# Grouping the whole-array matmuls of the row attention loops once a chunk, with two score banks

## The chip, the cores and the metric

One core of a Trainium2 chip runs the whole kernel: TensorE (PE; its weight loads are shown as PEld), VectorE (DVE), ScalarE (ACT), GpSimd (POOL) and the DMA queue of SyncE (SP). The metric is device time in microseconds (us), the median of several executions.

## The reference

The kernel computes a decoder of four layers on x of 2 batches x 256 tokens x 128 channels. Each layer adds a gated cross attention and a gated feed-forward part:

```
x = x + tanh(g_xattn[i]) * xattn_i(layernorm(x), context)
x = x + tanh(g_ffn[i]) * ffn_i(layernorm(x))
```

The change touches three attentions with 16 heads. In layer 1 there are two with heads of 32: one of the 256 tokens over themselves, and one of the tokens over the 512 rows of the context. In layer 2 there is one with heads of 64 over the context. Each is

```
a = softmax(einsum('bhsd,bhtd->bhst', q, k) * D ** (-0.5))
o = einsum('bhst,bhtd->bhsd', a, v)
```

and in the first of them the probabilities after the softmax are multiplied by a mask that keeps the later keys only (key index above query index), while the sums of the softmax are taken over all keys.

## The kernel before

`row_attention` (line 748) does all three. The text calls its three calls self (heads of 32, 256 keys, `later_only`), cross (heads of 32, 512 keys) and wide (heads of 64, 512 keys). A chunk is one batch and one group of R heads whose rows fill the 128 rows of TensorE: R is 4 with heads of 32 and 2 with heads of 64. A chunk has `n_steps` steps: 4 in self, 8 in cross, 4 in wide; there are 8, 8 and 16 chunks.

A step `("SU", s)` issues, on TensorE, the scores of step s by query (`scores_by_query`, into banks 0 to 2 in turn), and the scores by key of the step that lies `behind` = n_steps + 2 steps back (`scores_by_key`, into banks 3 to 5). The matmuls use the rows of one head only, so two heads (the two of wide, two of the four of self and cross) run beside each other on different row tiles. From the first kind DVE takes the row maximum (L964); before the bank is written again TensorE waits for that reduction (L810). The maximum, as two bf16 parts (L971, L972), is turned by TensorE (T, `turn_shift`, L852) and copied by ScalarE (L940); a matmul with ones then brings it into the bank of the scores by key (L827). ScalarE takes the exponential of these (L946) into one of `ring` buffers. GpSimd multiplies, in self alone, two of their blocks by the mask (L918), and adds up the blocks of a head over the key tiles (`fold`, L928, L930). V (`weigh_values`) multiplies values and probabilities into bank 6, columns 0 to 255; W (`sum_over_keys`) multiplies the folds by ones into columns 256 to 511 of the same bank. E copies the bank to SBUF (L952), N takes the reciprocal of the sums on DVE and multiplies (L977, L978).

T, V and W use all 128 rows of the array. The order in which all engines meet these pieces is one list, `events`: after the first step of a chunk stand T of the chunk before and W and E of the one three back, and after the middle step V of the chunk two back and N of the one three back. In self V also waits for the masks of its chunk:

```
if later_only:
    pe.wait_ge(masked_ready.sem, masked_ready.at(R * (v + 1)))
```

Ahead of the first T only scores by query are there, and after every third of these steps three matmuls with ones on bank 6 keep the array busy (`keep_busy`, L898).

## Time and profile before

| | |
|---|---|
| median of 3 executions | 995.46 us (992.65 to 998.05) |
| the profiled execution | 996.65 us, its span 994.8 us |
| mean granted TensorE clock | 0.938 of full |
| PE busy | 843.2 us, 85% of the span, 6194 matmuls |
| DVE busy | 565.2 us, 57% |
| ACT busy | 426.9 us, 43% |
| POOL busy | 222.9 us, 22% |

The shares are means over stages with different limits, so they say little about the three loops. A matmul's end is modelled, so a busy PE need not be at its peak, and starts are the safer readings. In brackets behind a row stands how long the engine was idle before it, and which engine's work ended that; "issue" means that the profile shows nothing it waited for.

### The profile page before, as it was taken

To read this page: it belongs to the slowest core of one execution; us is meant where nothing else is said; L and a number is where in the kernel's file an instruction comes from. 1 tells how busy PE (TensorE), PEld (TensorE's weight loads), DVE (VectorE), ACT (ScalarE), POOL (GpSimd) and SP (SyncE) were. 2 spreads that over 40 slices of the span, in tenths; PEclk is the share of its full clock that TensorE was granted. 3 is DMA by queue.
4 is the path that set the end of the run, shared out by engine and by line. 5 is a ranking of instruction groups with operands and counts; after the bars stand their busy time and mean duration, and the time that the engine had idled before them with its cause. 6 is when DMAs were issued, how large, how long until landed. Compare 5 with 4: busy or idle time off the path is not lost. (4 is left out here: it accounts for less than half of the span.)

```text
span 994.8 us, 16236 instructions
## 1 busy us (share of the span) xinstructions
PE 843.2 (85%) x6194; PEld 498.4 (50%) x6194; DVE 565.2 (57%) x1251; ACT 426.9 (43%) x650; POOL 222.9 (22%) x291
## 2 busy tenths in 40 slices
PE   5897994857796699967998999998797996899898
PEld 2563442343564356643346366665444674244576
DVE  4695875755783478735422667774375214585412
ACT  4352773432442245624531444442355442377342
POOL 5200000000672059930000056656100400000000
PEclk9898997878876899989999999999999998999899
DMA  5740004023000000004002200000240300600000
GB/s 155 200 87 1 1 1 159 1 79 133 1 1 0 1 1 1 2 1 113 17 1 103 103 1 1 2 1 1 64 112 1 75 24 1 237 2 1 1 1 12
DMA packets 10349, 42.34 MB, mean 43 GB/s; under 512 B 2040, under 2 KB 6008, under 8 KB 8904
## 3 DMA queue, kind: packets, MB, share of 16 engines
q1 hardware_dynamic: 9968, 40.12, 13.2%
q10 hardware_dynamic: 304, 1.18, 0.4%
q8 instruction: 50, 0.82, 0.3%
q14 instruction: 27, 0.22, 0.1%
HBM read 37.10 MB, written 4.19 MB: 42 GB/s over the span
## 5 line engine op out<-in xcount | busy, mean ns | idle before, releaser
L294 PE MATMUL ps<-arena 32*128 32x256 f32 (+4 forms) x1472 | 249.7, 405 | 5.1 <-PEq L105 3.2
L294 PEld LDWEIGHTS ps<-arena 32*128 32x128 f32 (+2 forms) x1472 | 159.2, 165 | 53.7 <-DVE negmax L707 18.4
L707 DVE TENSOR_REDUCE negmax<-ps 128x1 f32<-128x512 f32 (+1 forms) x192 | 126.1, 687 | 41.5 <-PE ps L294 39.1
L964 DVE TENSOR_REDUCE negmax<-ps 128x1 f32<-128x512 f32 (+1 forms) x160 | 104.3, 685 | 48.8 <-PE ps L294 48.3
L294 PE MATMUL ps<-onesb 128*128 128x512 bf16 x226 | 77.2, 454 | 58.8 <-PEq L105 51.7
L946 ACT ACTIVATE probs<-ps 128x512 f32<-128x512 f32 x140 | 79.6, 597 | 106.8 <-PE ps L294 106.2
L690 ACT ACTIVATE probs<-ps 128x1024 f32<-128x1024 f32 x96 | 97.6, 1019 | 37.9 <-PE ps L294 37.4
L294 PE MATMUL ps<-xnT,weights_odd 128*128 128x512 f32 x160 | 73.8, 593 | 0.0
L977 DVE RECIPROCAL out_sb<-out_sb 128x256 f32<-128x256 f32 x32 | 55.8, 1744 | 27.3 <-ACT out_sb L952 27.3
L1694 ACT ACTIVATE probs<-ps,weights_odd 128x512 f32<-128x512 f32 x64 | 44.0, 687 | 58.7 <-PE ps L294 58.6
L294 PEld LDWEIGHTS ps<-onesb 128*128 128x128 bf16 x226 | 21.8, 109 | 94.3 <-issue 71.5
L1738 DVE SCALAR_TENSOR_TENSOR yT<-ps,prob,yT 128x128 f32<-128x128 f32 x64 | 22.5, 351 | 76.4 <-PE ps L294 76.4
L294 PE MATMUL ps<-shiftT,onesb 32*128 32x512 bf16 (+1 forms) x160 | 58.0, 396 | 7.8 <-ACT shiftT L940 7.7
L648 PE MATMUL ps<-probs,big_v 128*32 128x256 f32 x768 | 61.4, 391 | 2.5 <-ACT probs L690 2.0
L294 PEld LDWEIGHTS ps<-weights_odd,probs 128*128 128x128 f32 x512 | 59.2, 192 | 6.0 <-issue 5.7
L294 PE MATMUL ps<-weights_odd,probs 128*128 128x128 f32 x512 | 59.6, 275 | 0.0
L683 ACT COPY arena<-ps 2x1024 bf16<-2x1024 bf16 x32 | 32.0, 1000 | 60.3 <-PE ps L620 59.6
L319 ACT ACT_TABLE_LOAD x12 | 15.4, 1283 | 87.2 <-PEq L105 87.2
L930 POOL TENSOR_TENSOR arena<-probs 128x256 f32<-128x256 f32 x52 | 38.0, 743 | 52.6 <-ACT probs L946 52.6
L930 POOL TENSOR_TENSOR x<-probs 128x256 f32<-128x256 f32 x32 | 23.7, 743 | 115.4 <-ACT probs L946 113.5
L294 PEld LDWEIGHTS ps<-xnT,weights_odd 128*128 128x128 f32 x160 | 29.5, 191 | 24.3 <-issue 23.9
L918 POOL TENSOR_TENSOR arena<-probs,consts 128x256 f32<-128x256 f32 x32 | 20.6, 644 | 88.1 <-ACT probs L946 87.9
(266 smaller groups left out, 1248.9 us busy)
## 6 DMA issues: line engine op xcount, KB each, us to landing
weights_odd<-in_w_L1f SPq DMA_DIRECT2D x1, 5120.0 KB, 15.1
weights_odd<-in_w_L2f SPq DMA_DIRECT2D x1, 4954.0 KB, 15.6
weights_odd<-in_w_L3f SPq DMA_DIRECT2D x1, 4180.0 KB, 14.5
weights_even<-in_w_L1x SPq DMA_DIRECT2D x1, 3594.0 KB, 12.2
arena<-q_scratch SPq DMA_DIRECT2D x24, 96.0 KB
arena<-context_q_scratch SPq DMA_DIRECT2D x24, 96.0 KB
context_k_scratch<-yT SPq DMA_DIRECT2D x4, 384.0 KB, 3.8
weights_even<-in_w_L2x SPq DMA_DIRECT2D x1, 1056.0 KB, 8.0
```

The lines of the kernel that those rows point to most:

```text
L294: return nc.tensor.matmul(out, lhsT, rhs, start=start, stop=stop, skip_group_check=skip)
L648: last = nc.tensor.matmul(ps[at:at + SLOT, 6, 0:S], st.value(b, kt, h0 + j), probs3[:, u % 3, half(j)], start=kt == 0, stop=kt == nkt - 1, ...
L683: nc.scalar.copy(st.q[0:2, h0:h0 + R, b * S:(b + 1) * S], turned.rearrange("p (j q) -> p j q", q=S)).then_inc(*shift_ready.up())
L690: nc.scalar.activation(probs3[:, n % 3, :], ps[:, i:i + 2, :].rearrange("p a q -> p (a q)"), ACT.Exp, scale=scale).then_inc(*probs_ready.up())
L707: nc.vector.tensor_reduce(negmax[:, chunk % 2, t, j:j + per_bank], ps[:, n % 2, :].rearrange("p (a k) -> p a k", k=Lk), AX, MAX, negate=Tr ...
L918: nc.gpsimd.tensor_tensor(masked[:, u % ring, :, :], diagonal, keep, MUL) \
L930: nc.gpsimd.tensor_tensor(total_, first, second, ADD).then_inc(*folded.up())
L946: nc.scalar.activation(prob(u), ps[:, 3 + u % 3, :], ACT.Exp, scale=scale) \
L964: nc.vector.tensor_reduce(into, scores, AX, MAX, negate=True).then_inc(*reduced.up())
L977: chain(dve, dve_step, nc.vector.reciprocal(sums, sums))
L1694: nc.scalar.activation(hT[:, e % 2, f, :], ps[:, f, :], ACT.Relu, bias=w("b1")[:, n:n + 1]) \
L1738: nc.vector.scalar_tensor_tensor(acc[:, t, :], ps[:, 4 + t, 0:P], prob8[:, t, e:e + 1], acc[:, t, :], MUL, ADD).then_inc(*dve_freed.up())
```

## The change

T, W and V stand together, once a chunk, after its first step, and so do E and N: V of the chunk two back moves from the middle step to that place, behind W of the chunk three back. W writes bank 2 and no longer shares V's bank, and the scores by query keep banks 0 and 1. The copy to SBUF becomes two of 256 columns: E, after V, and F, after W. V waits for E of the chunk before, W for F of the chunk before, and N for both.

```diff
--- before.py
+++ after.py
@@ -181,6 +181,7 @@
         probs_used = signal("probs_used")
         folded = signal("probs_folded")
         summed = signal("sums_ready")
+        sums_copied = signal("sums_copied")
         out_copied = signal("out_copied")
         out_turned = signal("out_turned")
         out_done = signal("out_normalised")
@@ -778,15 +779,17 @@
                 return chunk, i // R, (i + R // 2 + behind) % R
 
             events = []
-            for s in range(total + 3 * n_steps):
+            for s in range(total + 2 * n_steps):
                 if s < total or 0 <= s - behind < total:
                     events.append(("SU", s))
                 n, i = divmod(s - 1, n_steps)
                 if i == 0:
                     events += [("T", n - 1)] * (0 <= n - 1 < len(chunks))
-                    events += [("W", n - 3), ("E", n - 3)] * (0 <= n - 3 < len(chunks))
-                if i == n_steps // 2:
-                    events += [("V", n - 2)] * (0 <= n - 2 < len(chunks)) + [("N", n - 3)] * (0 <= n - 3 < len(chunks))
+                    events += [("W", n - 3), ("F", n - 3)] * (0 <= n - 3 < len(chunks))
+                    events += [("V", n - 2), ("E", n - 2)] * (0 <= n - 2 < len(chunks))
+                    events += [("N", n - 3)] * (0 <= n - 3 < len(chunks))
+            last = len(chunks) - 1
+            events += [("W", last), ("F", last), ("N", last)]
 
             def half(n, w=S):
                 return slice(n * w, (n + 1) * w)
@@ -806,12 +809,12 @@
                         chunk, r, j = s_step(s)
                         b, g = chunks[chunk]
                         rows = slice(RT * j, RT * j + D)
-                        if s >= 3:
-                            pe.wait_ge(reduced.sem, reduced.at(s - 2))
+                        if s >= 2:
+                            pe.wait_ge(reduced.sem, reduced.at(s - 1))
                         if rounds == 2:
                             q0 = b * S + r * P
-                            return [(ps[:, s % 3, 0:Lk], qT[rows, g, q0:q0 + P], kT[g][rows, b * Lk:(b + 1) * Lk])]
-                        return [(ps[:, s % 3, half(t)], qT[rows, g, b * S + t * P:b * S + (t + 1) * P],
+                            return [(ps[:, s % 2, 0:Lk], qT[rows, g, q0:q0 + P], kT[g][rows, b * Lk:(b + 1) * Lk])]
+                        return [(ps[:, s % 2, half(t)], qT[rows, g, b * S + t * P:b * S + (t + 1) * P],
                                  kT[g][rows, b * Lk:(b + 1) * Lk]) for t in range(2)]
 
                     def scores_by_key(u):
@@ -877,18 +880,20 @@
                                         weigh(num[:, 0:P], value(b, 1, g * R + j), prob(steps[j])[:, S:S + P],
                                               slot * j, False, False)
                                     last = weigh(num[:, k * P:(k + 1) * P], value(b, k, g * R + j),
-                                                 masked[:, steps[j] % ring, k, :], slot * j, k == 0, False)
+                                                 masked[:, steps[j] % ring, k, :], slot * j, k == 0, k == 1)
                         for k in range(0 if later_only else 2):
                             for j in range(R):
                                 last = weigh(ps[slot * j:slot * j + slot, 6, 0:S], value(b, 2 * r + k, g * R + j),
                                              prob(steps[j])[:, half(k)], slot * j, r == 0 and k == 0,
-                                             final and k == 1 and D == 8)
+                                             final and k == 1)
                         return last
 
                     def sum_over_keys(n):
+                        if n >= 1:
+                            pe.wait_ge(sums_copied.sem, sums_copied.at(n))
                         pe.wait_ge(folded.sem, folded.at(n_steps * (n + 1)))
                         for at in range(0, P, SLOT):
-                            last = weigh(ps[at:at + SLOT, 6, S:2 * S], ones[:, :], fold(n, at // slot), at, False, True)
+                            last = weigh(ps[at:at + SLOT, 2, 0:S], ones[:, :], fold(n, at // slot), at, True, True)
                         last.then_inc(*summed.up())
 
                     for kind, n in events:
@@ -946,10 +951,13 @@
                             nc.scalar.activation(prob(u), ps[:, 3 + u % 3, :], ACT.Exp, scale=scale) \
                                 .then_inc(*probs_ready.up())
                         elif kind == "E":
-                            act.wait_ge(summed.sem, summed.at(n + 1))
+                            act.wait_ge(probs_used.sem, probs_used.at(n + 1))
                             if n >= 2:
                                 act.wait_ge(out_done.sem, out_done.at(n - 1))
-                            nc.scalar.copy(out_sb[:, n % 2, :], ps[:, 6, :]).then_inc(*out_copied.up())
+                            nc.scalar.copy(out_sb[:, n % 2, 0:S], ps[:, 6, 0:S]).then_inc(*out_copied.up())
+                        elif kind == "F":
+                            act.wait_ge(summed.sem, summed.at(n + 1))
+                            nc.scalar.copy(out_sb[:, n % 2, S:2 * S], ps[:, 2, 0:S]).then_inc(*sums_copied.up())
 
                 @block.vector
                 def _(dve):
@@ -960,7 +968,7 @@
                             chunk, r, j = s_step(n)
                             dve.wait_ge(scores_ready.sem, scores_ready.at(n + 1))
                             into = negmax[:, chunk % 2, r:r + 1, j] if rounds == 2 else negmax[:, chunk % 2, :, j]
-                            scores = ps[:, n % 3, 0:Lk] if rounds == 2 else ps[:, n % 3, :].rearrange("p (t k) -> p t k", t=2)
+                            scores = ps[:, n % 2, 0:Lk] if rounds == 2 else ps[:, n % 2, :].rearrange("p (t k) -> p t k", t=2)
                             nc.vector.tensor_reduce(into, scores, AX, MAX, negate=True).then_inc(*reduced.up())
                             if n % n_steps == n_steps - 1:
                                 hi, lo = (row_parts[:, chunk % 2, :, x_:x_ + RT * (R - 1) + 1:RT] for x_ in range(2))
@@ -974,6 +982,7 @@
                             b, g = chunks[n]
                             out, sums = out_sb[:, n % 2, 0:S], out_sb[:, n % 2, S:2 * S]
                             dve.wait_ge(out_copied.sem, out_copied.at(n + 1))
+                            dve.wait_ge(sums_copied.sem, sums_copied.at(n + 1))
                             chain(dve, dve_step, nc.vector.reciprocal(sums, sums))
                             nc.vector.tensor_tensor(outT(g)[:, b * S:(b + 1) * S], out, sums, MUL).then_inc(*out_done.up())
 
```

TensorE's order in self around one boundary, before: T (two transposes, `constb,row_parts`), W (`arena,ones`), two steps (each a matmul of `shiftT,onesb` and four of scores), then V (`arena,big_v` and `probs,big_v`, of which the first two rows stand here).

```order
L852 MATMUL ps<-constb,row_parts 128x128 [waits shift_ready,shift_parts_ready]
L852 MATMUL ps<-constb,row_parts 128x128
L856 MATMUL ps<-arena,ones 32x256 [waits probs_folded]
L856 MATMUL ps<-arena,ones 32x256 x3
L294 MATMUL ps<-shiftT,onesb 128x512 [waits probs_ready,shift_ready]
L294 MATMUL ps<-arena 128x256 [waits scores_reduced]
L294 MATMUL ps<-arena 128x256 x3
L294 MATMUL ps<-shiftT,onesb 128x512 [waits probs_ready]
L294 MATMUL ps<-arena 128x256 [waits scores_reduced]
L294 MATMUL ps<-arena 128x256 x3
L856 MATMUL ps<-arena,big_v 32x128 [waits masked_ready,probs_ready,out_copied]
L856 MATMUL ps<-arena,big_v 32x128 x3
```

And with the change; the two rows of V are again its first.

```order
L295 MATMUL ps<-shiftT,onesb 128x512 [waits probs_ready]
L295 MATMUL ps<-arena 128x256 [waits scores_reduced]
L295 MATMUL ps<-arena 128x256 x3
L855 MATMUL ps<-constb,row_parts 128x128 [waits shift_ready,shift_parts_ready]
L855 MATMUL ps<-constb,row_parts 128x128
L859 MATMUL ps<-arena,ones 32x256 [waits probs_folded]
L859 MATMUL ps<-arena,ones 32x256 x3
L859 MATMUL ps<-arena,big_v 32x128 [waits masked_ready,probs_ready,out_copied]
L859 MATMUL ps<-arena,big_v 32x128 x3
```

V, with its waits for masks, probabilities and the copy of bank 6, now stands right behind W. The two steps that stood between them stand after V, so four steps run from one boundary to the next, and the last of them carries the last scores by key that V needs.

DVE's order in wide, a little over one chunk, before: the reductions, the two parts of the maximum, the reciprocal and the multiplication of N.

```order
L964 TENSOR_REDUCE negmax<-ps 128x1 [waits scores_ready] x4
L971 CAST row_parts<-negmax 128x4 [waits shift_turned,scores_reduced]
L972 TENSOR_TENSOR row_parts<-negmax,row_parts 128x4 [waits dve_step]
L977 RECIPROCAL out_sb<-out_sb 128x256 [waits out_copied]
L978 TENSOR_TENSOR y<-out_sb 128x256 [waits dve_step]
L964 TENSOR_REDUCE negmax<-ps 128x1 [waits scores_ready] x4
L971 CAST row_parts<-negmax 128x4 [waits shift_turned,scores_reduced]
```

With the change:

```order
L972 TENSOR_REDUCE negmax<-ps 128x1 [waits scores_ready] x2
L986 RECIPROCAL out_sb<-out_sb 128x256 [waits sums_copied,out_copied]
L987 TENSOR_TENSOR y<-out_sb 128x256 [waits dve_step]
L972 TENSOR_REDUCE negmax<-ps 128x1 [waits scores_ready] x2
L979 CAST row_parts<-negmax 128x4 [waits shift_turned,scores_reduced]
L980 TENSOR_TENSOR row_parts<-negmax,row_parts 128x4 [waits dve_step]
L972 TENSOR_REDUCE negmax<-ps 128x1 [waits scores_ready] x2
L986 RECIPROCAL out_sb<-out_sb 128x256 [waits sums_copied,out_copied]
```

N moved from behind the chunk's fourth reduction to behind its second, and waits for both copies; two reductions and the parts of the maximum, which T waits for, stand behind it.

## Rows read from the trace of the kernel before

**Rows 1.** Busy PE, PEld, DVE, ACT, POOL, granted clock: self, cross, a cross chunk.

```profile
244.00:312.00 68.00, 55.93 (x570) 35.62 (x571) 48.64 (x64) 25.72 (x49) 41.62 (x64) 0.77 0.00 1
348.00:436.00 88.00, 79.85 (x798) 51.28 (x799) 63.57 (x97) 42.74 (x81) 68.85 (x96) 0.99 0.01 2
...
372.09:381.19 9.10, 9.01 (x99) 6.20 (x99) 7.96 (x13) 5.19 (x10) 8.64 (x13) 1.00 0.00 0
```

**Rows 2.** Timeline, wide, one chunk, TensorE (start us, busy us, engine, line, operands).

```profile
641.09 0.28 PE L852 MATMUL ps<-constb,row_parts 128*128 128x128 bf16 x2
...
641.31 0.64 PE L856 MATMUL ps<-x,ones 128*32 128x256 f32 x8
...
642.11 0.39 PE L294 MATMUL ps<-shiftT,onesb 64*128 64x512 bf16 x1 [0.16 <-ACT shiftT L940]
...
643.07 0.38 PE L294 MATMUL ps<-shiftT,onesb 64*128 64x512 bf16 x1
...
644.24 1.95 PE L856 MATMUL ps<-probs,big_v 128*64 128x256 f32 x16
...
646.12 0.39 PE L294 MATMUL ps<-shiftT,onesb 64*128 64x512 bf16 x1
...
648.26 0.29 PE L852 MATMUL ps<-constb,row_parts 128*128 128x128 bf16 x2
```

**Rows 3.** Timeline, end of wide, TensorE's weight loads: W behind V.

```profile
686.89 0.16 PEld L856 LDWEIGHTS ps<-x,ones 128*32 128x32 f32 x8 [0.39 <-issue]
```

**Rows 4.** Timeline, run-in of cross: first scores, reductions, the fourth step's weight load.

```profile
348.66 1.13 PE L294 MATMUL ps<-arena 32*128 32x512 f32 x6 [1.07 <-PEq L105]
...
349.79 3.79 DVE L964 TENSOR_REDUCE negmax<-ps 128x1 f32<-128x512 f32 x6 [1.45 <-PE ps L294]
...
350.54 0.29 PEld L294 LDWEIGHTS ps<-arena 32*128 32x128 f32 x2 [0.48 <-DVE negmax L964]
```

**Rows 5.** Timeline, cross, the T of its first, third and last chunk.

```profile
356.50 0.28 PE L852 MATMUL ps<-constb,row_parts 128*128 128x128 bf16 x2
...
372.09 0.28 PE L852 MATMUL ps<-constb,row_parts 128*128 128x128 bf16 x2
...
417.64 0.29 PE L852 MATMUL ps<-constb,row_parts 128*128 128x128 bf16 x2
```

**Rows 6.** Timeline, self: second and last T; between them one V.

```profile
253.03 0.28 PE L852 MATMUL ps<-constb,row_parts 128*128 128x128 bf16 x2 [0.22 <-DVE row_parts L972]
...
260.56 0.64 POOL L918 TENSOR_TENSOR arena<-probs,consts 128x256 f32<-128x256 f32 x1
...
261.31 0.19 PEld L856 LDWEIGHTS ps<-arena,big_v 128*32 128x32 f32 x8 [0.50 <-issue]
...
261.84 0.64 POOL L918 TENSOR_TENSOR arena<-probs,consts 128x256 f32<-128x256 f32 x1
...
262.16 0.09 PEld L294 LDWEIGHTS ps<-shiftT,onesb 32*128 32x128 bf16 x1 [0.20 <-ACT probs L946]
...
263.45 1.08 ACT L946 ACTIVATE probs<-ps 128x512 f32<-128x512 f32 x2 [1.34 <-PE ps L294]
...
294.57 0.39 PE L852 MATMUL ps<-constb,row_parts 128*128 128x128 bf16 x2
```

**Rows 7.** Timeline, self: the long cast, and the same steps at half clock.

```profile
262.23 4.80 DVE L971 CAST row_parts<-negmax 128x8 bf16<-128x8 f32 x1
...
268.65 0.60 PE L294 MATMUL ps<-shiftT,onesb 32*128 32x512 bf16 x1
...
271.00 0.60 ACT L946 ACTIVATE probs<-ps 128x512 f32<-128x512 f32 x1 [1.63 <-PE ps L294]
271.67 0.64 POOL L918 TENSOR_TENSOR arena<-probs,consts 128x256 f32<-128x256 f32 x1 [4.69 <-ACT probs L946]
272.02 0.20 PEld L856 LDWEIGHTS ps<-arena,big_v 128*32 128x32 f32 x8 [0.65 <-issue]
...
273.47 0.10 PEld L294 LDWEIGHTS ps<-shiftT,onesb 32*128 32x128 bf16 x1 [0.38 <-issue]
```

## The prediction

> **What bounds the kernel now.** I read the busy time by stretch first. The change touches three loops: self (244 to 312 us), cross (348 to 436) and wide, the loop with heads of 64 (566 to 691); the rest of the span is untouched. In self TensorE was granted 0.77 of its full clock on average (it has two levels, 1.2 and 2.4 GHz), in cross 0.99, and in cross's steady chunk GpSimd worked 8.64 of 9.10 us [rows 1]. Then the timeline, chunk by chunk.
>
> *Wide* is bound by TensorE. From one T to the next are 7.17 us [rows 2]: T and W 1.02 (641.09 to 642.11), two steps 2.13, V 1.88 (644.24 to 646.12), two steps 2.14. So a chunk has two whole-array groups, with a change from row tiles and back around each.
>
> *Cross* runs from T to T in (417.64 - 372.09) / 5 = 9.11 us [rows 5], which is GpSimd's pace.
>
> *Self*: six chunks from 253.03 to 294.57, 6.92 us each [rows 6]. GpSimd takes 1.28 a step there (one mask and one fold, 260.56 to 261.84 [rows 6]), 5.1 a chunk. The mean is longer because one DVE cast took 4.80 us and TensorE then ran at half clock for part of the stretch [rows 7].
>
> **What the change costs and gives, part by part.**
>
> *1. One group in place of two, in wide.* In the merged group V follows W. T to W takes 0.22 (641.09 to 641.31). W shows 0.64 busy up to a modelled end; I take 0.5 until V can start, then 1.88 for V and the change back, 2.60 in all, where the two blocks took 1.02 + 1.88 = 2.90. One change into whole-array work goes too: two steps of 0.96 each (642.11 to 643.07) are 1.92, and V comes after 2.13, so a change is about 0.2. Gain 0.30 + 0.16 = 0.46 a chunk. Bounds: 0, if W to V costs as much as the changes that go, and 0.7, if the 0.39 us idle that the profile shows at such a change [rows 3] goes whole. V's own wait is covered here: it takes the first two of the chunk's exponentials first, which are two steps old.
>
> *2. Two score banks in wide.* On one bank the cycle is: scores start to reduction start 1.13 (348.66 to 349.79), the reduction 0.69, release 0.06 (its end to the weight load at 350.54, which waited for DVE) [rows 4]: 1.88 us, so a step may start every 0.63 on three banks and every 0.94 on two. Wide needs 0.96 a step: it just fits. I take 0.06 a chunk for weight loads no longer pulled ahead. With part 1: 15 merged groups x 0.40 = **-6.0 us**.
>
> *3. Two score banks in cross.* The steps use four row tiles and are limited by banks, not by the array. Steps then come in pairs, 1.88 us apart, the second 0.63 after the first (reductions follow at 3.79 / 6 = 0.63 [rows 4]). A chunk's eight steps are four pairs in one run: 3 x 1.88 + 0.63 + 1.17 (a step's start to the next whole-array matmul, 643.07 to 644.24 [rows 2]) = 7.44, and the group 2.60: 10.04 in place of 9.11. Five such chunks: +4.6. The first two intervals (356.50 to 372.09, 15.59) have no W and the first no V: about 8.2 + 9.5 = 17.7, +2.1. **+6.7 us**; bounds 0 (GpSimd keeps the pace) and +9.
>
> *4. V's wait in self.* V there also waits for the masks of the whole chunk, which GpSimd makes in order. Before, V stood two steps after the chunk's last exponential, and GpSimd ran on while those two steps made new work. Now V follows at once, TensorE issues no step until the last mask is there, and GpSimd then has one fold left. That closes a loop: last mask to V 0.11 (260.56 + 0.64 to 261.31), V to the next step 0.85 (to 262.16), step to exponential 1.29 (to 263.45) [rows 6], exponential 0.60 and hand-over 0.07 (271.00 to 271.67 [rows 7]), then three mask-and-fold steps and a mask, 3 x 1.28 + 0.64 = 4.48. Sum 7.40 a chunk. At half clock V to step is 1.45 (272.02 to 273.47) and step to exponential 2.35 (268.65 to 271.00) [rows 7]: 9.06. Six chunks against 41.5: +2.9 and +12.8 are the bounds. With the clock's share as it is now (0.77, some 46% of the time at half) 8.16: **+7.5 us**.
>
> *5. The run-in of each loop.* Before the first T there are only scores, three steps between keep-busy matmuls, which use the whole array and come after the third step. Three banks let three steps start together; on two the third starts 1.88 after the first. In cross two threes lose 1.88 each; the middle one already went 0.6 apart and loses 0.7: 4.5. Self has one of each, 2.6. In wide, where steps follow 0.96 apart anyway, two threes lose 0.9 each: 1.8. **+8.9 us**, at least half of it, since the first wait of each loop is certain.
>
> *6. The rest.* Copies of 512 columns split in two are on ScalarE, whose longest wait is for TensorE; nothing. The divide (N) now waits for W's copy, and two reductions queue behind it, but they belong to steps that TensorE issues only after V; nothing, unless the group gets shorter than copy and divide, some 2.6 us. Each loop's last copy is shorter by some 0.2: nothing.
>
> Sum: -6.0 + 6.7 + 7.5 + 8.9 = +17.1 on the profiled execution's 996.65. That one is 1.2 above the median, so 995.46 + 17.1 = 1012.6.
>
> **A rule against the change.** At T to W the array goes from 128 to 32 columns, and W starts 0.22 after T, the time of the two transposes [rows 2]. At the loop's end, where W follows V of 64 columns, 0.39 idle stands ahead of W [rows 3]. So some changes among whole-array forms cost nothing to be seen and one does. The Trainium skill (TensorEngine Tiling (Array Packing), Key Properties) says that a change of tiling mode, not just of tile, drains the engine; by it T, W and V of wide would still drain between each other. The first row speaks against it, the second for it. If W to V costs the 0.39 as well, wide keeps 0.01 a chunk and the sum is +23, 1018.5.
>
> **Rivals.**
>
> *A. The group still drains inside* (the change doesn't do what it says in wide): just worked out, 1018.5. For it the 0.39, against it the 0.22.
>
> *B. TensorE's clock falls in cross too.* In self the clock fell to half after TensorE had waited for the late cast, and in cross TensorE will pause at every pair. At half clock V and the steps' matmuls grow as in part 4 (1.45 for 0.85, 2.35 for 1.29): bank cycle 1.88 + 1.06 = 2.94, group 2.60 x 1.7 = 4.4, chunk 3 x 2.94 + 0.63 + 2.2 + 4.4 = 16 us, +6 more. Half of the eight chunks give +24 (1036), all +48 (1060). Against it: in cross's run-in TensorE pauses now and the stretch still has 0.99. The Trainium skill (TensorE: Matmul & The Clock Gate, A second HAM failure mode: psum-queue depth-cycling) says that short idles between matmul groups that cycle through banks make the clock swing between its levels; no row here shows it in cross.
>
> *C. Faster.* Place: wide's group. If the two changes around V and around T and W, with their waits, are all pause, a chunk shrinks to its streaming: four steps of 0.96, 3.84, and T, W and V at 0.22, 0.5 and some 1.6, 6.1 us, 15 x 1.07 = -16. With part 3 at 0 and parts 4 and 5 at their lower ends (+2.9, +4.5) that is -8.6, 987. It decides where wide's chunk falls under 6.4. Against it: V to the next step is 1.88 for sixteen matmuls, mostly work.
>
> *D. A wash.* Wide at -6, cross at GpSimd's pace, self at 7.40, run-ins at half: -6 + 0 + 2.9 + 4.5 = +1.4, 997.
>
> **How the numbers follow.** A measurement of this kernel tells some 0.5%, 5 us, from no change (the runs shown span 992.65 to 998.05). Forecast (1012.6, its own range 1001 to 1024) 0.47, A 0.15, B 0.13, C 0.12, D 0.13. Faster is C, 0.12. Same is D and the forecast's lowest end, 0.14. Slower is the rest, 0.74. From 994 to 1037 the range leaves out C and half of B.
>
> **What would show it.** In self: V waiting for GpSimd in every chunk, T to T 7.4 or more, GpSimd idle some 2 us a chunk. In cross: weight loads waiting for DVE's reductions, T to T near 10, GpSimd no longer filled. In wide: T to T near 6.8. First T of cross near 4.5 us later in its loop. I am wrong if cross still runs at 9.1, if self's V comes without a wait, or if wide's chunk stays at 7.2.

## The result

The changed kernel takes 1029.81 us (median of 4 runs, 1028.54 to 1031.47) where the kernel before, on the same chip, takes 994.06 (992.28 to 998.05): ratio 1.0355, 95% interval 1.0317 to 1.0393. It is slower by some 35 us; the forecast had +17, at 1012.6, with a range of 994 to 1037 and, for its own sum, 1001 to 1024.

The profiled execution took 1029.2 us, its span is 1027.4 against 994.8. Busy time by stretch, one row for each of the three loops (columns as in [rows 1]: PE, PEld, DVE, ACT, POOL, granted clock, DMA share, GB/s):

```profile
242.00:330.00 88.00, 68.26 (x573) 43.12 (x574) 45.52 (x65) 27.34 (x57) 41.38 (x64) 0.63 0.00 1
367.00:475.00 108.00, 93.74 (x798) 53.81 (x799) 65.92 (x96) 45.80 (x89) 68.55 (x96) 0.85 0.00 1
606.00:725.00 119.00, 113.37 (x874) 74.92 (x875) 88.24 (x128) 54.94 (x113) 69.85 (x97) 1.00 0.00 1
```

Self is granted 0.63 (0.77 before), cross 0.85 (0.99 before), wide all of it. From the start of the loop's first reduction to the start of its last multiplication, self went from 65.6 to 84.5 us, cross from 85.3 to 105.8, wide from 122.3 to 116.7: +18.9, +20.5 and -5.6. The rest of the span gave back 1.

**Wide**, timeline of TensorE over one chunk (matmuls, and the weight loads of W and V):

```profile
664.87 0.28 PE L855 MATMUL ps<-constb,row_parts 128*128 128x128 bf16 x2
665.08 0.16 PEld L859 LDWEIGHTS ps<-x,ones 128*32 128x32 f32 x8
665.08 0.64 PE L859 MATMUL ps<-x,ones 128*32 128x256 f32 x8
665.65 1.49 PEld L859 LDWEIGHTS ps<-probs,yT 128*64 128x64 f32 x16 [0.41 <-issue]
665.65 1.95 PE L859 MATMUL ps<-probs,yT 128*64 128x256 f32 x16
667.53 0.39 PE L295 MATMUL ps<-shiftT,onesb 64*128 64x512 bf16 x1
...
671.60 0.28 PE L855 MATMUL ps<-constb,row_parts 128*128 128x128 bf16 x2
```

T to W 0.21, W to V 0.57, V to the steps 1.88: the group takes 2.66 and the chunk 6.73, where it took 7.17 [rows 2].

**Self**, timeline of TensorE, the group twice:

```profile
268.03 0.28 PE L855 MATMUL ps<-constb,row_parts 128*128 128x128 bf16 x2
...
271.12 0.42 PE L859 MATMUL ps<-arena,big_v 128*32 128x128 f32 x8 [2.23 <-POOL arena L923]
...
271.94 0.39 PE L295 MATMUL ps<-shiftT,onesb 32*128 32x512 bf16 x1
...
276.94 0.39 PE L855 MATMUL ps<-constb,row_parts 128*128 128x128 bf16 x2
...
279.22 0.66 PE L859 MATMUL ps<-arena,big_v 128*32 128x128 f32 x8 [0.87 <-POOL arena L923]
...
285.18 0.29 PE L855 MATMUL ps<-constb,row_parts 128*128 128x128 bf16 x2
```

V waits for GpSimd's last mask (L923), in every chunk. The same V rows are 0.42 long in one chunk and 0.66 in the next: in the first TensorE is at the full clock (1.00 granted from 271 to 272.4 us), in the second at half (0.50 from 272.6 to 282). T to T is 8.91 and 8.24; over six chunks 8.54, where they took 6.92 [rows 6].

**Cross**, timeline of TensorE in the run-in, from the first scores to the first T:

```profile
367.09 1.13 PE L295 MATMUL ps<-arena 32*128 32x512 f32 x4 [1.06 <-PEq L105]
368.97 1.12 PE L295 MATMUL ps<-arena 32*128 32x512 f32 x2 [0.75 <-DVE negmax L972]
370.02 0.82 PE L295 MATMUL ps<-onesb 128*128 128x512 bf16 x3
...
373.00 2.07 PE L295 MATMUL ps<-arena 32*128 32x512 f32 x2 [0.58 <-DVE negmax L972]
375.00 1.46 PE L295 MATMUL ps<-onesb 128*128 128x512 bf16 x3
...
379.25 2.07 PE L295 MATMUL ps<-arena 32*128 32x512 f32 x2 [0.78 <-DVE negmax L972]
...
384.64 0.39 PE L855 MATMUL ps<-constb,row_parts 128*128 128x128 bf16 x2
```

The third step starts 1.88 after the first, as forecast. But soon after this first pause the clock falls (1.00 granted from 367.1 to 371.3 us, 0.50 from 371.5 to 384.6), and the same work takes nearly twice as long: the two matmuls of a step 2.07 for 1.12, the three keep-busy matmuls 1.46 for 0.82. The run-in, from the first scores to the first T, is 17.55 us instead of 7.84 [rows 4, 5]. And in the steady chunk:

```profile
426.94 0.29 PE L855 MATMUL ps<-constb,row_parts 128*128 128x128 bf16 x2
...
429.45 0.39 PE L295 MATMUL ps<-shiftT,onesb 32*128 32x512 bf16 x1
...
431.45 0.69 PE L295 MATMUL ps<-arena 32*128 32x512 f32 x2 [0.51 <-DVE negmax L972]
...
433.35 0.69 PE L295 MATMUL ps<-arena 32*128 32x512 f32 x2 [0.17 <-DVE negmax L972]
...
435.26 0.69 PE L295 MATMUL ps<-arena 32*128 32x512 f32 x2 [0.18 <-DVE negmax L972]
...
436.92 0.29 PE L855 MATMUL ps<-constb,row_parts 128*128 128x128 bf16 x2
```

The group takes 2.51, then pairs of steps follow 1.9 us apart, each waiting for DVE's reduction (L972): 9.93 a chunk over five, where GpSimd's pace had given 9.11.

### The profile page after: what moved, and what is told of

Its sections match the earlier page's. It is cut to its first block and busy times, and to the rows that moved or that the text cites. A ratio compares the mean times of both kernels' runs of the same rounds, so it can differ in the third digit from the quotient of the medians.

```text
span 1027.4 us, 16323 instructions
## 1 busy us (share of the span) xinstructions
PE 863.7 (84%) x6188; PEld 505.7 (49%) x6194; DVE 564.6 (55%) x1251; ACT 434.1 (42%) x682; POOL 222.4 (22%) x291
## 5 line engine op out<-in xcount | busy, mean ns | idle before, releaser
L295 PE MATMUL ps<-arena 32*128 32x256 f32 (+4 forms) x1472 | 267.4, 445 | 17.1 <-DVE negmax L972 11.4
L295 PEld LDWEIGHTS ps<-arena 32*128 32x128 f32 (+2 forms) x1472 | 165.3, 180 | 87.0 <-DVE negmax L972 33.2
L972 DVE TENSOR_REDUCE negmax<-ps 128x1 f32<-128x512 f32 (+1 forms) x160 | 104.8, 685 | 68.1 <-PE ps L295 68.1
L295 PE MATMUL ps<-onesb 128*128 128x512 bf16 x226 | 80.4, 471 | 58.6 <-PEq L105 52.0
L295 PE MATMUL ps<-shiftT,onesb 32*128 32x512 bf16 (+1 forms) x160 | 64.0, 422 | 1.4 <-ACT shiftT L945 1.4
L684 ACT COPY arena<-ps 2x1024 bf16<-2x1024 bf16 x32 | 32.0, 1000 | 60.5 <-PE ps L621 59.7
L923 POOL TENSOR_TENSOR arena<-probs,consts 128x256 f32<-128x256 f32 x32 | 20.4, 637 | 105.9 <-ACT probs L951 105.7
L295 PEld LDWEIGHTS ps<-xnT,weights_odd 128*128 128x128 f32 x160 | 29.5, 191 | 24.3 <-issue 23.9
```

The source lines that it names most:

```text
L295: return nc.tensor.matmul(out, lhsT, rhs, start=start, stop=stop, skip_group_check=skip)
L684: nc.scalar.copy(st.q[0:2, h0:h0 + R, b * S:(b + 1) * S], turned.rearrange("p (j q) -> p j q", q=S)).then_inc(*shift_ready.up())
L923: nc.gpsimd.tensor_tensor(masked[:, u % ring, :, :], diagonal, keep, MUL) \
L972: nc.vector.tensor_reduce(into, scores, AX, MAX, negate=True).then_inc(*reduced.up())
```

## The experiments

My theory: two things cost time, the third bank (run-ins, cross) and V's wait for masks (self), and both make TensorE pause so that its clock falls. The rival: the merged group itself costs time, as a whole chunk's steps then stand in one run. The table has the medians and ratios to the kernel before, and from one trace of each kernel, for each loop, its length from first reduction to last multiplication, its run-in (first reduction to first T; the expectations count it from the first scores, some 1.1 us earlier) and the mean chunk. In the edits, `...` stands for code left out, and lines are shortened to what changes.

| kernel | us | ratio (95%) | self: length, run-in, chunk | cross | wide |
|---|---|---|---|---|---|
| before | 994 to 995 | 1 | 65.6, 3.7, 6.92 | 85.3, 6.7, 9.11 | 122.3, 4.1, 7.17 |
| changed | 1029.81 | 1.0355 (1.0317-1.0393) | 84.5, 9.7, 8.54 | 105.8, 16.4, 9.93 | 116.7, 6.2, 6.74 |
| e1 | 1025.39 | 1.0321 (1.0260-1.0383) | 66.1, 9.9, 6.26 | 108.9, 17.1, 9.98 | 124.4, 6.2, 7.17 |
| e2 | 1031.81 | 1.0382 (1.0311-1.0452) | 86.2, 3.7, 9.67 | 88.2, 6.7, 9.82 | 127.3, 4.1, 7.59 |
| e3 | 1018.28 | 1.0245 (1.0185-1.0304) | 70.1, 9.9, 6.53 | 105.8, 16.2, 9.94 | 116.7, 6.2, 6.74 |
| e4 | 1020.03 | 1.0259 (1.0203-1.0316) | 82.4, 8.0, 8.48 | 93.4, 9.3, 9.95 | 115.5, 5.0, 6.74 |
| e5 | 1032.54 | 1.0372 (1.0341-1.0403) | 87.4, 3.7, 9.80 | 102.0, 6.7, 12.12 | 115.9, 4.1, 6.74 |
| e6 | 1002.05 | 1.0047 (1.0023-1.0071) | 57.9, 3.7, 6.37 | 98.7, 6.7, 11.79 | 115.9, 4.1, 6.74 |
| e7 | 1021.51 | 1.0256 (1.0227-1.0285) | 74.2, 9.7, 7.32 | 105.9, 16.5, 9.95 | 116.7, 6.2, 6.74 |
| e8 | 989.05 | 0.9931 (0.9910-0.9951) | 65.7, 3.7, 6.92 | 85.3, 6.7, 9.11 | 116.7, 6.2, 6.74 |
| e9 | 1003.21 | 1.0084 (1.0058-1.0110) | 75.9, 3.7, 8.48 | 84.7, 6.7, 8.89 | 119.2, 4.1, 7.02 |
| e10 | 987.70 | 0.9929 (0.9911-0.9947) | 60.5, 3.7, 6.22 | 85.3, 6.7, 9.11 | 119.2, 4.1, 7.02 |
| e11 | 983.24 | 0.9879 (0.9858-0.9899) | 57.0, 3.7, 6.22 | 85.3, 6.7, 9.11 | 115.5, 5.0, 6.74 |
| e12 | 1007.58 | 1.0131 (1.0088-1.0174) | 67.9, 5.0, 7.39 | 93.4, 9.3, 9.95 | 115.5, 5.0, 6.74 |

**e1, two banks and nothing else.** From the kernel before (the same in the reductions):

```diff
-if s >= 3: pe.wait_ge(reduced.sem, reduced.at(s - 2))
+if s >= 2: pe.wait_ge(reduced.sem, reduced.at(s - 1))
...
-ps[:, s % 3, 0:Lk]
+ps[:, s % 2, 0:Lk]
...
```

> The kernel before with one edit: the scores of the queries use two banks instead of three; T, W and V stand where they stood. Theory (the missing bank costs the run-ins and cross, and the pauses it makes cost the clock): the run-ins grow as in the changed kernel, self 4.8 to about 10.8, cross 7.8 to about 17.5, wide 5.2 to about 7.3 us; cross goes from T to T in 2 x 3.68 (two pairs of steps each half chunk) + 2.9 = about 10.3 us; self stays near 6.9 a chunk, since V there stands two steps behind its masks; wide stays near 7.2. Together +25 to +33, 1020 to 1027 us. Rival (the group of T, W and V in one place, with eight steps in a run behind it, is what costs cross its time, banks or not): cross stays near 9.1 a chunk and only the run-ins grow, by the forecast's +8.9 in all: about 1005 us.

All three run-ins and cross came out as in the changed kernel. So the banks cost those, without any merged group. Self kept its length: its run-in grew by 6, and what follows it got shorter by about as much (the longest cast there takes 0.75 us, where [rows 7] has one of 4.80). Wide's chunk stayed at 7.17: there two banks are enough, as part 2 said.

**e3, V of self a chunk later.** From the changed kernel:

```diff
+late = 3 if later_only else 2
...
-events += [("V", n - 2), ("E", n - 2)] * (0 <= n - 2 < len(chunks))
+events += [("V", n - late), ("E", n - late)] * (0 <= n - late < len(chunks))
+if i == (n_steps // 2 if later_only else 0):
     events += [("N", n - 3)] * (0 <= n - 3 < len(chunks))
...
```

> The changed kernel, but in self alone V takes the values of the chunk before (n - 3 instead of n - 2, at the same place beside T and W), and N follows half a chunk later; two banks as in the change. Theory (V's wait for the masks of the chunk just finished closes the loop through GpSimd): the wait of V for GpSimd is gone and self's chunk falls from 8.54 to 6.9 or less (GpSimd's own 5.1 is the floor); run-in of self stays near 10.8; the loop's end is one or two us longer. Six or seven chunks of 1.6 less 2: -8 to -10, 1020 to 1022 us. Rival (the two banks or the clock make self's chunk long, the mask wait only shows where the time ends): self stays at 8.2 to 8.5, 1029 to 1032 us.

Timeline of e3, one chunk of self:

```profile
278.31 0.28 PE L857 MATMUL ps<-constb,row_parts 128*128 128x128 bf16 x2 [0.26 <-DVE row_parts L984]
...
278.98 0.40 PE L861 MATMUL ps<-arena,big_v 128*32 128x128 f32 x8
```

V comes without a wait, and self's chunk fell from 8.54 to 6.53 with the banks and the run-in unchanged: the mask wait is what made it long. N is later here too; e2 and e5, below, differ in N's place, and self's chunk is 9.67 and 9.80 there, so that alone shortens nothing.

**e4, keep-busy matmuls in the pauses of the run-in.**

```diff
-if n < behind and n % 3 == 2:
+if n < behind and n % 2 == 1:
     keep_busy(3, 6)
```

> The changed kernel, but in the run-in of each loop the keep-busy matmuls stand behind every second step (where TensorE pauses with two banks) instead of every third. Theory (the run-ins grew past the forecast because TensorE's clock fell to half in their pauses): the granted clock stays near 1 there, cross's run-in falls from 17.55 to about 10 (five pairs, 1.88 apart), self's from 10.8 to about 6 to 7, wide's stays near 7, and cross's first two chunks, which ran at half clock too, fall from 22.4 to about 17.7. Together -12 to -17: 1013 to 1018 us. Rival (the clock is a bystander and the chain scores, reduction, scores alone sets the run-in): nothing falls, and the added matmuls cost up to 2 us: 1030 to 1032 us.

In cross it came out as the theory said: first two chunks 17.58 (22.44 in the changed kernel), run-in from first scores to first T 10.4. Windows and timeline of e4 there:

```profile
366.00:400.00 34.00, 31.35 (x257) 17.18 (x253) 23.19 (x38) 14.36 (x27) 18.52 (x27) 1.00 0.00 1
```

```profile
365.61 1.13 PE L295 MATMUL ps<-arena 32*128 32x512 f32 x4 [1.07 <-PEq L105]
...
376.00 0.28 PE L855 MATMUL ps<-constb,row_parts 128*128 128x128 bf16 x2
```

The same window of the changed kernel:

```profile
366.00:400.00 34.00, 29.87 (x129) 12.67 (x129) 13.81 (x23) 6.74 (x12) 8.45 (x12) 0.60 0.00 0
```

More matmuls are issued and the stretch is faster. In self the expectation missed: no row of TensorE's shows a pause there behind the first scores, and the clock still fell (1.00 from 244 to 246.4 us, 0.50 from 246.6 to 250), so the run-in only went from 9.7 to 8.0 and the whole ended 2 us above the theory's range. That the pauses cost the clock is shown for cross, then, and not for self's run-in.

**e7, keep-busy matmuls while V of self waits.**

```diff
 if n >= 1: pe.wait_ge(out_copied.sem, out_copied.at(n))
+if later_only: keep_busy(6, 6)
```

> The changed kernel, with six keep-busy matmuls (1.3 us at the full clock) ahead of V in self, where TensorE otherwise sits idle until the masks are there. Theory (self's chunk is the loop through GpSimd, 7.4 at full clock, and only the clock makes it 8.54; the idle time there is what lets the clock fall): the clock rises towards 1, the chunk falls to 7.4 to 7.7, self is 6 to 8 us shorter, 1022 to 1024 us. Rival (the clock falls for another reason, or was set by the run-in): the clock stays mixed, the chunk stays at 8.5 or grows by up to 1 us where the six take 2.6 us at half clock: 1030 to 1038 us.

Timeline of e7, one chunk of self, and its window:

```profile
284.52 0.28 PE L855 MATMUL ps<-constb,row_parts 128*128 128x128 bf16 x2
...
285.31 1.47 PE L295 MATMUL ps<-onesb 128*128 128x512 bf16 x6
287.54 0.43 PE L859 MATMUL ps<-arena,big_v 128*32 128x128 f32 x8 [0.77 <-POOL arena L925]
```

```profile
280.00:300.00 20.00, 17.07 (x222) 10.73 (x222) 15.28 (x24) 8.98 (x20) 13.28 (x21) 1.00 0.01 2
```

V still waits for GpSimd, the clock is 1.00, and T to T is 7.41 to 7.42 in four chunks running. Part 4's loop at the full clock was 7.40.

**e12, both keep-busy edits.**

> The changed kernel with both keep-busy edits: pairs in the run-ins and six matmuls ahead of V in self. Nothing else is repaired: two banks, the merged group and V's wait for the masks stay. Theory (what the change cost beyond the forecast is half-clock time, in two places that don't overlap): the two gains add, 1029.8 - 9.8 - 8.3 = 1011.7 us, and self's chunk is 7.4, cross's run-in and first two intervals 9.3 and 17.6 us. Rival (the clock lost in self's run-in eats the gain, or the two overlap): 1017 us or more.

The two gains add (18.1 us by e4 and e7, 22.2 measured). The 4 us more lie within the spread of the runs, 1003.74 to 1014.12; the trace in the table is of the fastest, with a mean granted clock of 0.95 where the others had 0.937 to 0.94. In it self's run-in is 5.0 (8.0 with the pairs alone). The two traces differ before the loop begins: from 230 to 233 us 0.50 was granted in e12 and 1.00 in e4, on the same code. So why the clock held in this run-in stays open, and a part of the gain may be chance.

**e2, three banks, W behind V.** From the changed kernel. W's sums go to the free half of T's bank, which T's copy must have left, so W stands last:

```diff
-events += [("W", n - 3), ("F", n - 3)] * (0 <= n - 3 < len(chunks))
 events += [("V", n - 2), ("E", n - 2)] * (0 <= n - 2 < len(chunks))
-events += [("N", n - 3)] * (0 <= n - 3 < len(chunks))
+events += [("W", n - 3), ("F", n - 3), ("N", n - 3)] * (0 <= n - 3 < len(chunks))
...
-weigh(ps[at:at + SLOT, 2, 0:S], ones[:, :], fold(n, at // slot), at, True, True)
+weigh(ps[at:at + SLOT, 7, S:2 * S], ones[:, :], fold(n, at // slot), at, True, True)
...
```

> The changed kernel with three score banks again: W writes its sums into the free half of T's bank, behind V (order T, V, W). Theory (banks, not the group, cost cross and the run-ins): run-ins as before the change (4.8, 7.8, 5.2 us), cross at GpSimd's 9.1 us a chunk with the clock at full, wide near 6.7 a chunk, and self still at 8.2 to 8.5 a chunk because V waits there for the masks. Sum -7 in wide and +8 to +10 in self: about 995 to 999 us. Rival (the group itself costs cross its time): cross about 10 a chunk and a late first chunk as in the changed kernel, over 1008 us. Second rival (wide's gain came from the order of W ahead of V, or is tied to two banks): wide 7.0 or more.

The run-ins are as before, as the theory said, and the rest missed by 33 us. Wide's 7.59 is what the second rival had (7.0 or more), cross's 9.82 looks like the first rival, and self's 9.67 is above every expectation. Timeline of e2, one chunk of wide, VectorE and TensorE:

```profile
669.57 1.75 DVE L988 RECIPROCAL out_sb<-out_sb 128x256 f32<-128x256 f32 x1 [2.15 <-ACT out_sb L962]
671.35 0.58 DVE L989 TENSOR_TENSOR y<-out_sb 128x256 f32<-128x256 f32 x1
671.86 1.27 DVE L974 TENSOR_REDUCE negmax<-ps 128x1 f32<-128x512 f32 x2
```

```profile
672.59 1.13 PE L295 MATMUL ps<-arena 64*128 64x512 f32 x6 [0.35 <-DVE negmax L974]
```

N waits for the copy of W's sums, now the last work of the group; its 2.3 us then stand in front of the reductions, and the chunk's fourth step waits for one (its weight load by 0.84). In the change N is covered, because W comes first and V runs beside the copy and the divide. In cross a step waits for such a reduction as well, at the full clock (1.00 from 370 to 440 us):

```profile
406.40 0.69 PE L295 MATMUL ps<-arena 32*128 32x512 f32 x2 [1.15 <-DVE negmax L974]
```

In self W, now behind V, comes into the loop through GpSimd: at half clock V to the next step is 2.30 (273.52 to 275.82 us), and 1.45 where W stands ahead of V (263.20 to 264.65 in e9, below). No run tests this by itself.

**e5, N half a chunk later, and e6, V of self later as well.** From e2; e6 adds e3's `late`.

```diff
-events += [("W", n - 3), ("F", n - 3), ("N", n - 3)] * (0 <= n - 3 < len(chunks))
+events += [("W", n - 3), ("F", n - 3)] * (0 <= n - 3 < len(chunks))
+if i == n_steps // 2:
+    events += [("N", n - 3)] * (0 <= n - 3 < len(chunks))
...
```

> The three-bank version of before (order T, V, W, sums in T's bank), with N half a chunk later, so that the reductions of the group's neighbours do not queue behind a divide that waits for W. Theory (in the three-bank run the 0.85 us that wide's chunk was longer came from DVE: N waits for the copy of W's sums, then takes 2.3 us, and the fourth step of the chunk waits for a reduction behind it): wide 6.7 a chunk or less, cross at GpSimd's 9.0 to 9.1, run-ins as in the kernel before (4.8, 7.8, 5.2 us), self's chunk between 7.4 (clock at full) and 8.5, because V still waits there for the masks. Wide -7, self +4 to +11: 992 to 999 us. Rival (W behind V costs by itself, or the merged group costs cross its time even on three banks): wide stays at 7.6 and cross near 9.8, over 1015 us.

> The same with three banks and N late, and in self V takes the values of the chunk before, so that it has no masks to wait for. Theory (banks, mask wait and the divide's place are the three losses of the change; the merged group itself is a gain): run-ins as before, self's chunk 5.2 to 6.5 with one chunk more of run-out, cross 9.1, wide 6.7: self -3 to +1, cross 0, wide -7, 985 to 990 us, faster than the kernel before. Rival (something else in the merged group costs self or cross its time): over 993 us.

Wide is mended (6.74), which settles the cause of its 7.59. The totals lie 33 and 12 us above the theory's ranges, where the rivals had them: cross got worse, 12.1 and 11.8 a chunk, and e5's self is at 9.80, with W behind V as in e2. Timeline of e5, cross:

```profile
415.11 1.74 DVE L992 RECIPROCAL out_sb<-out_sb 128x256 f32<-128x256 f32 x1
416.88 0.42 DVE L993 TENSOR_TENSOR y<-out_sb 128x256 f32<-128x256 f32 x1
417.23 1.28 DVE L978 TENSOR_REDUCE negmax<-ps 128x1 f32<-128x512 f32 x2
```

```profile
417.97 1.93 PE L295 MATMUL ps<-arena 32*128 32x512 f32 x6 [1.44 <-DVE negmax L978]
```

In the middle of the run of steps no whole-array work stands beside the divide any more; TensorE waits 1.44 for the reductions behind it and its clock falls (0.75 to 0.90 between 400 and 450 us). The kernel before has N at this place, but with V beside it. e6 differs from e5 only in self's V, and self is 29.5 us shorter (57.9 for 87.4): the mask wait again.

**e9, three banks in the change's own order.** W's sums in the values' bank, the values in T's bank:

```diff
-ps[at:at + SLOT, 2, 0:S]
+ps[at:at + SLOT, 6, 0:S]
...
-num = ps[slot * j:slot * j + slot, 6, 0:S]
+num = ps[slot * j:slot * j + slot, 7, 0:S]
...
+pe.wait_ge(shift_ready.sem, shift_ready.at(min(n + 2, len(chunks))))
...
```

> The changed kernel's own order (T, W, V, with N right behind) on three score banks: W's sums go into the bank of the values, V's numerators into T's bank, so V waits for the copy of the turned shift, which runs beside W. The two earlier three-bank runs had W behind V, and DVE's divide then stood where no long whole-array work covered it. Theory (with W first, V covers the copy and the divide, and with three banks no step waits for a reduction): run-ins 4.8, 7.8, 5.2 us as in the kernel before, cross at GpSimd's 9.0 to 9.1 from T to T with the clock at full, wide 6.6 to 6.8, self 7.4 to 8.5 since V still waits for the masks there. Wide -6 to -8, self +6 to +13, cross 0: 995 to 1001 us. Rival (a whole chunk's steps in a run behind one group cost cross its time on any number of banks): cross at 9.8 or more with the clock falling, 1008 us or more.

Timeline of e9: two T of cross, and T, W and V of a chunk of wide.

```profile
406.68 0.29 PE L857 MATMUL ps<-constb,row_parts 128*128 128x128 bf16 x2 [0.54 <-DVE row_parts L983]
...
415.63 0.28 PE L857 MATMUL ps<-constb,row_parts 128*128 128x128 bf16 x2 [0.54 <-DVE row_parts L983]
```

```profile
662.60 0.28 PE L857 MATMUL ps<-constb,row_parts 128*128 128x128 bf16 x2
662.82 0.64 PE L861 MATMUL ps<-x,ones 128*32 128x256 f32 x8
663.67 1.95 PE L861 MATMUL ps<-probs,big_v 128*64 128x256 f32 x16 [0.21 <-issue]
```

Cross runs at 8.95 here, less than the 9.11 before: the rival falls, a whole chunk's steps behind one group cost nothing if a third bank is there and N is covered. Self kept the mask wait (8.48). The total is 2 us above the theory's range: wide is 7.02, not 6.6 to 6.8, because V now waits for the copy of T's result (0.85 from W to V in place of 0.57). So with a third bank the change costs 0.8% instead of 3.6%, and that includes 0.28 a chunk which wide pays for the exchange of banks.

**e8, the change in wide alone** (the other two loops as in the kernel before).

> The kernel before, with the change in wide alone; self and cross keep three banks and their two groups. Theory (wide's part of the change is a gain by itself, T to T 6.74 for 7.17, less 2 us of run-in): self and cross as before, wide 118.3 for 123.9 us: -5.6, 989 to 990 us. Rival (wide's gain depends on what the other loops leave behind, such as the clock): wide stays over 121, 993 us or more.

989.05 us, as expected: wide's part is a gain by itself, and this version is faster than both kernels, by 0.7% and by 4%.

**e10 and e11, combinations:** cross as before, self as in e6; wide as in e9 (e10), or as in e4 (e11).

> A combination: cross as in the kernel before; wide with the merged group T, W, V on three banks; self with three banks, the group T, V, W, V taking the values of the chunk before, N half a chunk later. Theory (each loop's gain stands by itself): cross 9.1 a chunk as before, wide 115 to 117 from first reduction to last multiplication (122.3 before), self 58 to 62 (65.6 before): 980 to 986 us, ratio 0.985 to 0.991. Rival (self's short loop came from a clock that happened to hold): self 64 or more, 987 to 990 us, no better than wide alone.

> The combination once more with another wide: there the change as it stands (two banks, T, W, V) with the keep-busy matmuls behind every second step of the run-in, in place of three banks with values in T's bank, where V waited for the copy of the turned shift. Theory (that wait made wide's chunk 7.02 instead of 6.74): wide 115.5 us from first reduction to last multiplication where the combination before had 119.2, self near 60 and cross 85.3 as there: 987.7 - 3.7 = 984 us, ratio about 0.989. Rival (self's length varies by more than that from run to run): 987 us or more.

e10's wide was expected at 115 to 117, and has the length of e9, whose form it shares, 119.2; so its time fell into the rival's range, though self is 60.5, as the theory had it. e11 is the fastest of all, 983.24 us: 1.2% under the kernel before, 4.5% under the change. Of the 4.5 us between the two, wide's 3.7 follow from the edit; self, of the same code, is 60.5 in one trace and 57.0 in the other.

## Why the prediction had the sign and half the size

The sign held, and so did three mechanisms: wide's gain, V's wait for the masks, and the pauses for want of a bank. Three sizes did not hold, each for clock time. Against the terms, in the profiled executions:

- *Parts 1 and 2 (wide, -6.0).* Held: T to T 6.74, forecast 6.77; 93.42 us for the 14 chunks from the second T to the last, where they took 99.62. (By its own rows a change is 2.13 - 1.92 = 0.21, and its sum takes 0.16; with 0.21 it would be 6.72.) W to V cost 0.57 (0.5 taken). The weight load ahead of V shows 0.41 idle, the one ahead of W none. The Trainium skill (TensorEngine Tiling (Array Packing), Key Properties) says that a change of tiling mode drains the engine; the trace agrees at W to V (0.41) and shows no idle at T to W. Rival A falls: the idle that it priced is there, but it is part of the 0.57 and does not come on top of the 0.5.
- *Part 3 (cross, +6.7).* The five steady chunks held: +4.1 for +4.6. The first two intervals were mis-sized: 22.44 instead of 17.7, +6.8 for +2.1. With the clock held at full (e4) they are 17.58.
- *Part 4 (self, +7.5).* The loop through GpSimd held (7.42 at the full clock in e7 and e12, forecast 7.40). The share of half clock was mis-sized: I kept the 0.77 of before, the loop got 0.63 (its six chunks 0.70, where part 4's own mix gives 8.40 for the 8.54 measured); the six chunks cost +9.7, and the interval before them, at half clock, +2.2.
- *Part 5 (run-ins, +8.9).* This is the step that failed: it priced the run-ins at the full clock, and they cost +9.7 in cross, +6.0 in self and +2.1 in wide, 17.8 in all, with the clock at half for most of the first two (0.50 from 371.5 to 384.6 us in cross). With matmuls behind every second step it is 2.6, 1.3 and 0.9 (e12), less than forecast. The pauses themselves were forecast; that the clock falls there was not.
- *Part 6 (nothing).* Held in the change, but it hung on W standing ahead of V, as e2 showed.

These terms add up to -6.2 + 4.1 + 6.8 + 9.7 + 2.2 + 17.8 = +34.4, and the spans differ by 32.6. Of what is over the forecast's +17.1 the run-ins have 8.9, cross's first two intervals 4.7 and self 4.4. The measured time lies above the 1001 to 1024 that the forecast gave its own sum; that the stated range holds it is due to the half of B that was taken in.

The cause of the excess is rival B's, in a narrower place. I spoke against B with "in cross's run-in TensorE pauses now and the stretch still has 0.99", and that, read on three banks, was no evidence for two. B in turn put the half clock into cross's steady chunks, and those run at 1.00 (400 to 430 us) in spite of their pauses. The Trainium skill (TensorE: Matmul & The Clock Gate, A second HAM failure mode: psum-queue depth-cycling) describes matmul groups that cycle through banks with short idles and a clock that swings; the run-in of cross and the chunks behind it agree (0.60 from 366 to 400 us, against 1.00 in e4), the steady chunk with its pairs does not (1.00).

With the clock mended (e12) the change costs 1.3%, some 13 us. At the full clock throughout, the forecast's own terms give -6.0 + 6.7 + 2.9 + 8.9 = +12.5. That the two are so near is partly luck: e12's run-ins cost 4.8 of the 8.9, and its profiled run is only 7.1 longer in span than the kernel before.

## What to carry to other kernels

Before a score bank is given away, count what a step waits for in the run-in, where nothing else fills the pauses, and price those pauses at the half clock too. When work is moved next to work that makes its input, look for the engine in between (GpSimd's masks here) and for what was covered by the old place (the divide here). A change to a shared routine is worth trying in each loop that calls it by itself: here one of three gained, and the other two hid it in the sum.

## What was not expected of the hardware

Idle matmul slots filled with useless matmuls made two loops faster: cross's run-in by 7.2 us (e4), self's chunk from 8.54 to 7.32 (e7).

The long cast of the kernel before [rows 7] comes again. In e8 it takes 4.80 us, in e6 and e10 5.59 and 5.58. In e11 it takes 5.59; timeline of VectorE and GpSimd:

```profile
261.42 5.59 DVE L1219 CAST row_parts<-negmax 128x8 bf16<-128x8 f32 x1
```

```profile
266.26 0.72 POOL L1173 TENSOR_TENSOR arena<-probs 128x256 f32<-128x256 f32 x1
```

The cast ends at 267.01, when GpSimd's unbroken row of masks and folds ends (266.98); nine of GpSimd's instructions pass in it. In the changed kernel, where GpSimd pauses in each chunk, no cast takes over 0.28. The Trainium skill (SBUF — State Buffer, SBUF: two separate sides) says that VectorE, in some forms of instruction, and GpSimd exclude each other from a port that they share, for a whole instruction; the ends agree with that, but the cast waits through nine instructions, not one. No run moved the cast to show the cause.
